# Another order for the opening of a conditional-mixing and routed low-rank FFN kernel: tile 0's attention columns by a product of their own, all W_base transposes ahead of the first mix

## The chip, the cores and the metric

The kernel runs on one core of a Trainium2 chip. The metric is the time of one execution on the device in microseconds, the median of several runs. Its engines are TensorE (PE; its weight loads are PEld), VectorE (DVE), ScalarE (ACT), GpSimd (POOL) and SyncE (SP), which only issues DMAs here.

## What is computed

x is 128 samples of 32 channels by 512. Each sample's 32x32 channel mixing matrix is a blend of eight, with weights (attention) that a small two-layer network makes of the sample's condition. The mixed rows y go through a 512x512 layer W_base, and a low-rank path (rank 16, eight experts, softmax routing), and are added to x:

```python
h = gelu(cond @ W0 + b0); h = gelu(h @ W1 + b1)
att = softmax(h @ W2 + b2)                                 # (128, 8)
y = einsum('boi,bih->boh', einsum('bk,koi->boi', att, weight), x) + (att @ bias_k)[:, :, None]
result = y @ W_base.T + b_base
ax = y @ A_w.T                                             # (.., 16)
probs = softmax(y @ router_w.T)                            # (.., 8)
mixed = einsum('bseq,bse->bsq', einsum('bsr,erq->bseq', ax, cores), probs)
out = x + result + mixed @ B_w.T * 2.0
```

## The kernel before

The 4096 rows of x are 32 tiles of 128 rows, four samples to a tile. A tile (g, j) is number 8g + j. All engines run their own program, written out in order by hand, and meet in semaphores; no scheduler moves anything. So the order of the code in each engine's block is the order of its queue, and a waiting instruction holds up all behind it on its engine.

*The opening* makes what all tiles need. TensorE transposes the condition (L469), multiplies by W0 (L473), W1 (L481), W2 (L485, the logits), with gelu on ScalarE between them (L611, L616). VectorE and ScalarE make the softmax: clog (L767), its maximum (L769), the exponentials cexp (L618, which needs a table load first), 1/sum (L772). From these VectorE makes att_t (L774), 128x256, the attention of each sample placed in the column of its tile, and att_s (L777). TensorE multiplies att_t by a selection matrix (L495): attcol, for all 32 tiles, the eight weights of each row's sample. ScalarE copies it to SBUF (L624). For tile 0 VectorE then makes term0 = kwrep * attcol (L785), the sum over the eight (L788), and the block matrix ablk (L790), 128x128. For all other tiles GpSimd does the same (`mixing_matrix`, L346 to L366), ahead by four tiles. kwrep (L476, L613) is the eight weight matrices, repeated for the rows of a tile.

Beside this, W_base is transposed on TensorE in four blocks `transposes_w(0)` to `(3)` (L461), each into one PSUM bank; ScalarE takes the high part of each (`high_w`, L600), VectorE the low part (`low_w`, L684 into WT_l). A_w and router_w likewise (arT, L489, L621). High and low together make a float32 product of three passes in the float32r form. `sum_w` adds up rows of W_base: blocks 0 and 1 on VectorE (L742), 2 and 3 on ScalarE (L636). kbblk (L759) with attm (L498) gives the bias columns (L511, L512), and L509 a row of sums.

*A tile* is then: `mix` (L409), four float32 matmuls of x by ablk, in eight records, which give y transposed; `high_yT` on ScalarE (L580) and `low_yT` on VectorE (L684 into yT_l); `product` (L427), half 0 with 12 matmuls of 280 columns, half 1 with 12 of 256; the softmax of the routing on VectorE and ScalarE; `z_transpose` (L436), `core_product` (L440) and `tail` (L448) for the low-rank path; and the sum with x (`final`, L729). In `step(g, j)` TensorE does product half 0 of tile t, the core product of t - 1, the mix of t + 2, and half 1 of t with the tail of t - 1 inside. The mixes of tiles 0 and 1 stand ahead of the steps. In step 0, the transposes of B_w (`transposes_bw`, L520) stand behind half 0; they write into the last bank of W_base and so wait for the four `low_w`:

```python
518:                 pe.wait_ge(wT_l_ok, O // P)
```

`keep_busy(n)` (L456) puts n transposes of the identity, whose result nobody reads, into TensorE's queue. The table WARM says how many at each place: ahead of the condition 9, then 3, 1 and 2 along the small network, 5 ahead of L495, 4 ahead of the first mix.

Of the kernel before, what the change touches and what calls it, by code (L numbers as in the profile page):

```python
# [11 lines left out]
P = 128  # L12
GROUP = 8

WARM = {"start": 9, "condT": 3, "h1": 1, "h2": 2, "clog": 5, "wide": 4, "ablk": 8}


def adaln_ffn(nc, x, cond, W0, b0, W1, b1, W2, b2, weight, bias_k, W_base, b_base, A_w, B_w,
# [27 lines left out]
    with ExitStack() as ctx:  # L46
        def sb(name, shape, dt=F32):
            return ctx.enter_context(nc.sbuf_tensor(name, shape, dt))
# [4 lines left out]
        def sem(name):  # L53
            return ctx.enter_context(nc.semaphore(name))
# [27 lines left out]
        att_t = sb("att_t", [P, TILES, KC])  # L82
        att_s = sb("att_s", [P, SPT, KC])
# [23 lines left out]
        scrap = sb("scrap", [P, 2, D])  # L107
# [28 lines left out]
        attcol_ps = pq[:, 1, 0:TILES * KC]  # L136
        arT = px[:, 0:DC * SM]
# [41 lines left out]
        crinv_ok, att_t_ok, att_s_ok = sem("crinv_ok"), sem("att_t_ok"), sem("att_s_ok")  # L179
# [53 lines left out]
        def is_tile(g, j, t):  # L233

            return isinstance(g, int) and tile_of(g, j) == t
# [86 lines left out]
        def _(pool):  # L322
# [7 lines left out]
            pool.dma_start(bb_row[:], b_base.unsqueeze(0)).then_inc(ld_bb, 16)  # L330
# [13 lines left out]
            pool.wait_ge(bb_l_ok, 1)  # L344

# [50 lines left out]
        def _(pe):  # L396
            def mix(g, j):

                t = tile_of(g, j)
                pe.wait_ge(ld_x[j], 16 * (g + 1))  # L400
                if not is_tile(g, j, 1):
                    wait_past(pe, yT_l_ok, t - 1)
                if first(g, j):
                    pe.wait_ge(ablk0_ok, 1)
                else:
                    pe.wait_ge(ablk_ok, t)
                moving = ablk[:, j % ABUFS].rearrange("p s o -> p (s o)")
# [80 lines left out]
            for k in range(DC):  # L488
                last = pe.transpose(arT[:, k * SM:(k + 1) * SM], ar_sb[:, k * P:(k + 1) * P], ident[0:SM, 0:SM])  # L489
            last.then_inc(arT_ps, 1)  # L490
            keep_busy(WARM["clog"])
            pe.wait_ge(sel_ok, 1)
            pe.wait_ge(kwrep_ok, 1)
            pe.wait_ge(att_t_ok, 1)
            pe.matmul(attcol_ps, sel[:].rearrange("p s i -> p (s i)"), att_t[:].rearrange("p t k -> p (t k)"),  # L495
                      start=True, stop=True).then_inc(attcol_ps_ok, 1)
            pe.wait_ge(att_s_ok, 1)
            pe.matmul(attm_ps, att_s[:].rearrange("p s k -> p (s k)"), tmask[:],  # L498
                      start=True, stop=True).then_inc(attm_ps_ok, 1)
            transposes_w(1)  # L500
            keep_busy(WARM["wide"])
            pe.wait_ge(arT_l_ok, 1)
            mix(0, 0)
            transposes_w(2)
            transposes_w(3)
# [8 lines left out]
            mix(0, 1)  # L514
# [8 lines left out]
            def column_sums():  # L523

                pe.wait_ge(wsum_d_ok, 2)
                pe.wait_ge(wsum_act_ok, 2)
                pe.transpose(wsumT, wsum_col[:], ident[:]).then_inc(wsum_ps, 1)

            def step(g, j):
                r = back(g, j, 1)  # L530
                if first(*r):
                    pe.wait_ge(wsum_l_ok, 1)
                    pe.wait_ge(yT_l_ok, 1)
                product(g, j, 0)
# [42 lines left out]
        def _(act):  # L577
# [19 lines left out]
            def high_w(c):  # L597
# [8 lines left out]
            act.dma_start(b2_bc[:], b2.unsqueeze(0).to_broadcast([P, KC])).then_inc(ld_b2, 16)  # L606
            act.wait_ge(one_set, 1)
# [4 lines left out]
            act.wait_ge(kwrep_ps_ok, 1)  # L612
            act.activation(kwrep[:].rearrange("p k o -> p (k o)"), kwrep_ps, ACT.Copy).then_inc(kwrep_ok, 1)  # L613
# [8 lines left out]
                           ACT.Copy).then_inc(arT_h_ok, 1)  # L622
            act.wait_ge(attcol_ps_ok, 1)
# [3 lines left out]
            high_w(1)  # L627
# [3 lines left out]
            high_yT(0, 1)  # L631

            def sum_w(c):

                act.wait_ge(ld_wb[c], 16)
                act.activation(scrap[:, c % 2], Wb_sb[:, c, :], ACT.Copy,  # L636
                               accum_out=wsum_col[:, c:c + 1]).then_inc(wsum_act_ok, 1)

            sum_w(2)
# [42 lines left out]
        def _(dve):  # L682
# [56 lines left out]
            def sum_w(c):  # L739
# [17 lines left out]
            dve.wait_ge(ld_kb, 16)  # L757
            dve.wait_ge(masks_ok, 3)
            dve.tensor_tensor(kbblk[:], kbrep[:].unsqueeze(1).to_broadcast([SK, SPT, CH]),  # L759
                              skmask[:].unsqueeze(2).to_broadcast([SK, SPT, CH]), ALU.mult).then_inc(kbblk_ok, 1)  # L760
            dve.wait_ge(ld_ar, 32)
            dve.tensor_reduce(wsum_a[:], ar_sb[:], AX_X, ALU.add).then_inc(wsum_a_ok, 1)
            sum_w(0)
# [6 lines left out]
            sum_w(1)  # L770
# [3 lines left out]
            dve.scalar_tensor_tensor(out=att_t[:], in0=cexp[:].unsqueeze(1).to_broadcast([P, TILES, KC]),  # L774
                                     scalar=crinv[:, 0:1], in1=tmask[:].unsqueeze(2).to_broadcast([P, TILES, KC]),
                                     op0=ALU.mult, op1=ALU.mult).then_inc(att_t_ok, 1)
# [3 lines left out]
            low_w(0)  # L780
            dve.wait_ge(arT_h_ok, 1)
            low(WT_l[:, :, 0, OH:OH + SM], arT.rearrange("p (c s) -> p c s", c=DC),
                WT_h[:, :, 0, OH:OH + SM]).then_inc(arT_l_ok, 1)
            dve.wait_ge(attcol_ok, 1)
            dve.tensor_tensor(term0[:], kwrep[:], attcol[:, 0, :].unsqueeze(2).to_broadcast([P, KC, CH]),  # L785
# [20 lines left out]
            low_yT(0, 1)  # L806
# [10 lines left out]
            def step(g, j):  # L817
# [51 lines left out]
```

## Time and profile before

| | us |
|---|---|
| median of 3 runs | 165.05 |
| lowest and highest | 164.45, 167.1 |
| the profiled execution, its own time | 165.82 |
| its span (first to last instruction) | 162.8 |
| TensorE busy | 157.6 (97% of the span) |
| VectorE, ScalarE, GpSimd busy | 90.5, 58.6, 80.3 |

The profile is of one execution. In the timeline, a row is one instruction or several alike in sequence: start, length in us from the first start to the last end, engine, line, operation, what it writes and reads, the number of records, and the idle time before it with what ended it. Matmuls are pipelined and their ends are modelled, so one reads TensorE by the starts: from one row's start to the next one's. A float32 matmul is two records.

### The profile page before, as it was taken

Reading aid. Unit: us, or ns where it says so; the run is one execution under the profiler, and the core shown is the slowest. Engines: PE = TensorE matmul, PEld = TensorE weight load, DVE = VectorE, ACT = ScalarE, POOL = GpSimd, SP = SyncE. Lnnn points to the kernel's source line nnn. Section 1 sums busy time; section 2 is a strip of 40 time slices with the busy share of each in tenths; the row PEclk is TensorE's granted clock in tenths of the full one; section 3 lists DMA queues with packets and bytes.
Section 4 is the critical chain, followed back from the end, with each engine's and each line's share of the span. In section 5 each row is a group of like instructions: output and inputs, shape, how many; then the busy total and the mean of one; then the engine's idle time right before and its main releaser. Section 6 shows DMA issues by size and latency. Waiting matters only on the chain.

```text
span 162.8 us, 3839 instructions
## 1 busy us (share of the span) xinstructions
PE 157.6 (97%) x1252; PEld 154.0 (95%) x1252; DVE 90.5 (56%) x257; ACT 58.6 (36%) x183; POOL 80.3 (49%) x204
## 2 busy tenths in 40 slices
PE   6999999999999999999999999999999999999991
PEld 6778999999999999999999999999999999999990
DVE  2375756666555555556666555555556666555552
ACT  3544663333333323333333333323333333333230
POOL 7648878855545555555455455555555543000000
PEclk9999999999999999999999999999999999999998
DMA  3870027323433333333333344333323331111113
GB/s 68 284 246 0 9 75 264 120 98 106 131 133 129 129 129 127 103 106 119 114 93 125 129 129 129 129 129 124 113 94 120 105 106 51 64 68 64 64 64 129
DMA packets 11593, 18.39 MB, mean 113 GB/s; under 512 B 2194, under 2 KB 2962, under 8 KB 11580
## 3 DMA queue, kind: packets, MB, share of 16 engines
q1 hardware_dynamic: 10812, 18.12, 33.3%
q0 software_dynamic: 192, 0.10, 0.3%
q8 instruction: 7, 0.11, 0.3%
q10 hardware_dynamic: 576, 0.01, 0.2%
q14 instruction: 6, 0.05, 0.1%
HBM read 9.77 MB, written 8.39 MB: 112 GB/s over the span
## 4 chain that ended last, share of the span: by engine, by line
PE 96%; DVE 1%; issue 1%; POOL 0%; ACT 0%; DVEq 0%; POOLq 0%; ACTq 0%
PE pm L427 57%; PE px L409 17%; PE pm L448 5%; PE pz L440 4%; PE pq L456 3%; PE pz L436 2%; PE pm L461 2%; PE pq L427 1%; PE pq L409 1%; PE pq L495 1%; PE pz L481 0%; PE pz L473 0%; PE pz L485 0%; PE px L489 0%; DVE out_sb L729 0%
## 5 line engine op out<-in xcount | busy, mean ns | idle before, releaser
L427 PE MATMUL pm<-WT_h,yT_h 128*128 128x280 f32 (+1 forms) x248 | 76.5, 308 | 0.0
L427 PE MATMUL pm<-WT_l,yT_h 128*128 128x280 f32 (+1 forms) x248 | 71.1, 287 | 0.0
L427 PE MATMUL pm<-WT_h,yT_l 128*128 128x280 f32 (+1 forms) x248 | 71.0, 286 | 0.0
L427 PEld LDWEIGHTS pm<-WT_h,yT_h 128*128 128x128 f32 x248 | 47.0, 189 | 0.1
L427 PEld LDWEIGHTS pm<-WT_l,yT_h 128*128 128x128 f32 x248 | 47.1, 190 | 0.0
L427 PEld LDWEIGHTS pm<-WT_h,yT_l 128*128 128x128 f32 x248 | 46.8, 189 | 0.0
L373 POOL CAST tail_s<-bias_rows 3x128 fp32r<-3x128 f32 (+1 forms) x32 | 9.3, 291 | 54.0 <-PE pm L448 53.7
L409 PE MATMUL px<-ablk,x_sb 128*128 128x128 f32 x248 | 33.2, 277 | 0.0
L695 DVE SCALAR_TENSOR_TENSOR small<-wsum_s,aggb_col,pm 128x24 f32<-128x24 f32 x31 | 7.4, 240 | 45.2 <-PE pm L427 45.1
L409 PEld LDWEIGHTS px<-ablk,x_sb 128*128 128x128 f32 x248 | 30.5, 194 | 0.4 <-issue 0.4
L595 ACT ACTIVATE tail_s<-pz 96x128 fp32r<-96x128 f32 x31 | 8.5, 274 | 46.4 <-PE pz L440 46.4
L729 DVE TENSOR_TENSOR out_sb<-pm,x_sb 128x512 f32<-128x512 f32 x31 | 21.4, 692 | 3.4 <-PE pm L448 1.8
L352 POOL TENSOR_TENSOR term<-kwrep,attcol 128x256 f32<-128x256 f32 x31 | 19.3, 623 | 8.1 <-POOL tail_s L373 4.0
L684 DVE TENSOR_TENSOR yT_l<-px,yT_h 128x512 fp32r<-128x512 f32 (+1 forms) x32 | 21.2, 665 | 1.7 <-ACT yT_h L580 1.7
L590 ACT ACTIVATE zT<-pz 128x128 f32<-128x128 f32 x31 | 8.6, 277 | 35.3 <-PE pz L436 35.3
L580 ACT ACTIVATE yT_h<-px 128x512 fp32r<-128x512 f32 x31 | 18.5, 597 | 5.5 <-PE px L409 4.1
L356 POOL TENSOR_TENSOR term<-term 128x128 f32<-128x128 f32 x31 | 14.3, 461 | 2.4
L365 POOL TENSOR_TENSOR ablk<-term,bmask 128x128 f32<-128x128 f32 x31 | 12.4, 400 | 3.1 <-POOL term L362 1.3
L707 DVE SCALAR_TENSOR_TENSOR z<-small,rinv,eprob 128x128 f32<-128x128 f32 x32 | 11.6, 361 | 3.2
L448 PE MATMUL pm<-tail_w,tail_s 128*128 128x256 f32 x62 | 12.4, 281 | 0.0
L440 PE MATMUL pz<-zT,core 128*96 128x128 f32 x62 | 11.8, 271 | 0.0
L359 POOL TENSOR_TENSOR term<-term 128x64 f32<-128x64 f32 x31 | 10.0, 322 | 2.4
(122 smaller groups left out, 151.6 us busy)
## 6 DMA issues: line engine op xcount, KB each, us to landing
x_sb<-in_x_dram SPq DMA_DIRECT2D x32, 256.0 KB, 2.7
out_dram<-out_sb SPq DMA_DIRECT2D x31, 256.0 KB, 2.0
Wb_sb<-in_L_ffn_W_base_dram SPq DMA_DIRECT2D x4, 256.0 KB, 4.4
out_dram<-out_sb SPq DMA_DIRECT2D x2, 128.0 KB, 1.8
W_sb<-in_L_cond_W_dram SPq DMA_DIRECT2D x2, 64.0 KB, 2.6
cond_sb<-in_cond_dram SPq DMA_DIRECT2D x1, 64.0 KB, 2.2
bias_rows<-aggb_hl SPq DMA_DIRECT2D x3, 16.0 KB, 2.2
tail_w<-wsum_hl SPq DMA_DIRECT2D x3, 2.0 KB
```

Source lines behind the costliest of these rows:

```text
L352: pool.tensor_tensor(term[:], kwrep[:], attcol[:, bass.ds(m, 1), :].rearrange("p t k -> p (t k)").unsqueeze(2) .to_broadcast([P, KC, CH]), ...
L356: pool.tensor_tensor(flat[:, 0:4 * CH], flat[:, 0:4 * CH], flat[:, 4 * CH:8 * CH], ALU.add).then_inc(half_ok, 1)
L359: pool.tensor_tensor(flat[:, 0:2 * CH], flat[:, 0:2 * CH], flat[:, 2 * CH:4 * CH], ALU.add).then_inc(quarter_ok, 1)
L365: pool.tensor_tensor(ablk[:, j % ABUFS], term[:, 0:1, :].to_broadcast([P, SPT, CH]), bmask[:].unsqueeze(2).to_broadcast([P, SPT, CH]), ALU ...
L409: last = pe.matmul(yT_bank(g, j)[:, k * P:(k + 1) * P], x_sb[:, j, k * P:(k + 1) * P], moving, start=True, stop=True)
L427: last = pe.matmul(pm_of(g, j)[:, half, 0:COLS[half]], s[:, j % YBUFS, k, :], w[:, k, half, 0:COLS[half]], start=(k == 0 and n == 0), stop ...
L440: pe.matmul(pmT(g, j), core3[:], zT[:], start=True, stop=True).then_inc(mT_ps, 1)
L448: pe.matmul(pm_of(g, j)[:, half, 0:OH], tail_s[:, par, :], tail_w[:, half * OH:(half + 1) * OH], start=False, stop=True, skip_group_check= ...
L580: act.activation(yT_h[:, j % YBUFS].rearrange("p c t -> p (c t)"), yT_bank(g, j), ACT.Copy).then_inc(yT_h_ok, 1)
L684: return dve.tensor_tensor(out_, whole, high.bitcast(F32), ALU.subtract)
L707: dve.scalar_tensor_tensor(out=z[:], in0=small[:, 0:R].unsqueeze(1).to_broadcast([P, E, R]), scalar=rinv[:, 0:1], in1=eprob[:].unsqueeze(2 ...
L729: dve.tensor_tensor(out_sb[:, j, :].rearrange("p (h o) -> p h o", h=2), pm_of(g, j)[:, :, 0:OH], x_sb[:, j, :].rearrange("p (h o) -> p h o ...
```

## The change

A small product of tile 0 alone, attcol0 (att, 128x8), takes the place of L495 in tile 0's chain; VectorE reads it from PSUM. att_t for all tiles is made by GpSimd, and its product, attcol, stands later. `transposes_w(1)`, `(2)` and `(3)` stand ahead of the first mix, and tile 1's mix, with its high and low parts, moves into step 0, behind the first product. On VectorE the tile 0 chain is ahead of low_w(0); kbblk and one sum move back, and kwrep's copy comes over from ScalarE. Block 1's sum goes to ScalarE, b_base's load to ScalarE's queue. The numbers of fillers change. In the diff, hunks that only declare tiles and semaphores are left out.

```diff
-WARM = {"start": 9, "condT": 3, "h1": 1, "h2": 2, "clog": 5, "wide": 4, "ablk": 8}
+WARM = {"start": 9, "condT": 3, "h1": 2, "h2": 4, "att": 2, "ablk": 3, "y0": 4}
...
+        attcol0_ps = pz[:, 2 * P + TILES:2 * P + TILES + KC]
...
-            pool.dma_start(bb_row[:], b_base.unsqueeze(0)).then_inc(ld_bb, 16)
...
+            pool.wait_ge(bb_l_ok, 1)
             pool.wait_ge(masks_ok, 2)
+            pool.wait_ge(att_ok, 1)
+            pool.tensor_tensor(att_t[:], att[:].unsqueeze(1).to_broadcast([P, TILES, KC]),
+                               tmask[:].unsqueeze(2).to_broadcast([P, TILES, KC]), ALU.mult).then_inc(att_t_ok, 1)
+            pool.wait_ge(att_t_ok, 1)
...
-                if not is_tile(g, j, 1):
+                if is_tile(g, j, 2):
+                    pe.wait_ge(y0_l_ok, 2)
+                elif not is_tile(g, j, 1):
                     wait_past(pe, yT_l_ok, t - 1)
...
-            keep_busy(WARM["clog"])
+            transposes_w(1)
+            keep_busy(WARM["att"])
             pe.wait_ge(sel_ok, 1)
             pe.wait_ge(kwrep_ok, 1)
+            pe.wait_ge(att_ok, 1)
+            pe.matmul(attcol0_ps, sel[0:SPT].rearrange("p s i -> p (s i)"), att[0:SPT, :],
+                      start=True, stop=True).then_inc(attcol0_ps_ok, 1)
+            transposes_w(2)
             pe.wait_ge(att_t_ok, 1)
             pe.matmul(attcol_ps, sel[:].rearrange("p s i -> p (s i)"), att_t[:].rearrange("p t k -> p (t k)"),
                       start=True, stop=True).then_inc(attcol_ps_ok, 1)
+            transposes_w(3)
             pe.wait_ge(att_s_ok, 1)
+            pe.wait_ge(term0_ok, 1)
             pe.matmul(attm_ps, att_s[:].rearrange("p s k -> p (s k)"), tmask[:],
                       start=True, stop=True).then_inc(attm_ps_ok, 1)
-            transposes_w(1)
-            keep_busy(WARM["wide"])
+            keep_busy(WARM["ablk"])
             pe.wait_ge(arT_l_ok, 1)
             mix(0, 0)
-            transposes_w(2)
-            transposes_w(3)
...
-            mix(0, 1)
+            keep_busy(WARM["y0"])
...
-                pe.wait_ge(wsum_d_ok, 2)
-                pe.wait_ge(wsum_act_ok, 2)
+                pe.wait_ge(wsum_d_ok, 1)
+                pe.wait_ge(wsum_act_ok, 3)
...
+                if first(g, j):
+                    mix(0, 1)
                 mix(*ahead(g, j, 2))
...
+            act.dma_start(bb_row[:], b_base.unsqueeze(0)).then_inc(ld_bb, 16)
...
-            act.wait_ge(kwrep_ps_ok, 1)
-            act.activation(kwrep[:].rearrange("p k o -> p (k o)"), kwrep_ps, ACT.Copy).then_inc(kwrep_ok, 1)
...
+            high_w(1)
             act.wait_ge(attcol_ps_ok, 1)
...
-            high_w(1)
             high_yT(0, 0)
             high_w(2)
             high_w(3)
-            high_yT(0, 1)
...
+            sum_w(1)
             sum_w(2)
...
                 if first(g, j):
+                    high_yT(0, 1)
                     act.wait_ge(wsum_ps, 1)
...
-            dve.wait_ge(ld_kb, 16)
-            dve.wait_ge(masks_ok, 3)
-            dve.tensor_tensor(kbblk[:], kbrep[:].unsqueeze(1).to_broadcast([SK, SPT, CH]),
-                              skmask[:].unsqueeze(2).to_broadcast([SK, SPT, CH]), ALU.mult).then_inc(kbblk_ok, 1)
+            dve.wait_ge(kwrep_ps_ok, 1)
+            dve.tensor_copy(kwrep[:].rearrange("p k o -> p (k o)"), kwrep_ps).then_inc(kwrep_ok, 1)
...
-            sum_w(0)
...
-            sum_w(1)
+            sum_w(0)
...
-            dve.scalar_tensor_tensor(out=att_t[:], in0=cexp[:].unsqueeze(1).to_broadcast([P, TILES, KC]),
-                                     scalar=crinv[:, 0:1], in1=tmask[:].unsqueeze(2).to_broadcast([P, TILES, KC]),
-                                     op0=ALU.mult, op1=ALU.mult).then_inc(att_t_ok, 1)
+            dve.tensor_scalar(att[:], cexp[:], crinv[:, 0:1], None, ALU.mult).then_inc(att_ok, 1)
...
-            low_w(0)
-            dve.wait_ge(arT_h_ok, 1)
-            low(WT_l[:, :, 0, OH:OH + SM], arT.rearrange("p (c s) -> p c s", c=DC),
-                WT_h[:, :, 0, OH:OH + SM]).then_inc(arT_l_ok, 1)
-            dve.wait_ge(attcol_ok, 1)
-            dve.tensor_tensor(term0[:], kwrep[:], attcol[:, 0, :].unsqueeze(2).to_broadcast([P, KC, CH]),
+            dve.wait_ge(attcol0_ps_ok, 1)
+            dve.tensor_tensor(term0[:], kwrep[:], attcol0_ps.unsqueeze(2).to_broadcast([P, KC, CH]),
                               ALU.mult).then_inc(term0_ok, 1)
...
+            low_w(0)
+            dve.wait_ge(arT_h_ok, 1)
+            low(WT_l[:, :, 0, OH:OH + SM], arT.rearrange("p (c s) -> p c s", c=DC),
+                WT_h[:, :, 0, OH:OH + SM]).then_inc(arT_l_ok, 1)
             low_w(1)
...
             low_w(2)
             low_w(3)
-            low_yT(0, 1)
...
+                if first(g, j):
+                    low_yT(0, 1)
                 low_yT(*ahead(g, j, 2))
```

TensorE's queue from the A_w and router_w transposes (into px from ar_sb) to the first mix (px from ablk and x_sb), before:

```order
L489 MATMUL px<-ident,ar_sb 128x24 x4
L456 MATMUL pq<-ident 128x128 x5
L495 MATMUL pq<-att_t,sel 128x256
L498 MATMUL pz<-tmask,att_s 32x32
L461 MATMUL pm<-ident,Wb_sb 128x128 x4
L456 MATMUL pq<-ident 128x128 x4
L409 MATMUL px<-ablk,x_sb 128x128 x4
L461 MATMUL pm<-ident,Wb_sb 128x128 x8
```

and now, where L463 are the fillers, L468 the W_base blocks, L503 attcol0, L507 attcol, L512 attm and L416 the mix:

```order
L496 MATMUL px<-ident,ar_sb 128x24 x4
L468 MATMUL pm<-ident,Wb_sb 128x128 x4
L463 MATMUL pq<-ident 128x128 x2
L503 MATMUL pz<-att,sel 128x8
L468 MATMUL pm<-ident,Wb_sb 128x128 x4
L507 MATMUL pq<-att_t,sel 128x256
L468 MATMUL pm<-ident,Wb_sb 128x128 x4
L512 MATMUL pz<-tmask,att_s 32x32
L463 MATMUL pq<-ident 128x128 x3
L416 MATMUL px<-ablk,x_sb 128x128 x4
```

Eight of the W_base transposes moved from behind the mix to ahead of it, the other four from behind the attention product to ahead of it, and the attention product lost its place to attcol0.

TensorE's queue around the end of the first tile's product half 0 (its last row stands first), before:

```order
L427 MATMUL pm<-WT_h,yT_l 128x280
L520 MATMUL pm<-ident,Bw_sb 16x128 x4
L409 MATMUL px<-ablk,x_sb 128x128 x4
L527 MATMUL pm<-ident,wsum_col 4x128
L427 MATMUL pm<-WT_h,yT_h 128x256
```

and now:

```order
L434 MATMUL pm<-WT_h,yT_l 128x280
L531 MATMUL pm<-ident,Bw_sb 16x128 x4
L416 MATMUL pq<-ablk,x_sb 128x128 x4
L416 MATMUL px<-ablk,x_sb 128x128 x4
L538 MATMUL pm<-ident,wsum_col 4x128
```

The mix into pq is tile 1's; it stood ahead of the whole product before.

VectorE's queue from the low parts of tile 0's y (yT_l from px) on, before:

```order
L684 TENSOR_TENSOR yT_l<-px,yT_h 128x256 x2
L799 COPY wsum_s<-pz 128x24
L800 COPY aggb_col<-pz 128x32
L801 CAST aggb_hl<-pz 32x128
L684 TENSOR_TENSOR aggb_hl<-pz,aggb_hl 32x128
L684 TENSOR_TENSOR WT_l<-pm,WT_h 128x4x128 x2
L684 TENSOR_TENSOR yT_l<-pq,yT_h 128x512
L695 SCALAR_TENSOR_TENSOR small<-wsum_s,aggb_col,pm 128x24
```

and now, with WT_l x2 the low parts of W_base's blocks 2 and 3:

```order
L697 TENSOR_TENSOR yT_l<-px,yT_h 128x256 x2
L811 COPY wsum_s<-pz 128x24
L812 COPY aggb_col<-pz 128x32
L813 CAST aggb_hl<-pz 32x128
L697 TENSOR_TENSOR aggb_hl<-pz,aggb_hl 32x128
L697 TENSOR_TENSOR WT_l<-pm,WT_h 128x4x128 x2
L708 SCALAR_TENSOR_TENSOR small<-wsum_s,aggb_col,pm 128x24
L712 TENSOR_REDUCE nmax<-small 128x1
L697 TENSOR_TENSOR wsum_hl<-pm,wsum_hl 4x128
L717 RECIPROCAL rinv<-esum 128x1
L720 SCALAR_TENSOR_TENSOR z<-small,rinv,eprob 128x128
L697 TENSOR_TENSOR yT_l<-pq,yT_h 128x512
```

Tile 1's low part (yT_l from pq) moved behind tile 0's routing; the low parts of W_base's last two blocks kept their place.

## Rows read from the trace of the kernel before

**Rows 1.** The page: shares of the chain that ended last, by engine.

```profile
PE 96%; DVE 1%; issue 1%; POOL 0%; ACT 0%; DVEq 0%; POOLq 0%; ACTq 0%
```

**Rows 2.** Timeline of TensorE, 6 to 18 us.

```profile
6.36 0.64 PE L456 MATMUL pq<-ident 128*128 128x128 f32 x2
7.18 0.56 PE L485 MATMUL pz<-W_sb,h2T 128*128 128x8 f32 x2 [0.18 <-ACT h2T L616]
7.59 1.09 PE L461 MATMUL pm<-ident,Wb_sb 128*128 128x128 f32 x4
8.62 0.62 PE L489 MATMUL px<-ident,ar_sb 24*128 24x24 f32 x4
9.17 1.33 PE L456 MATMUL pq<-ident 128*128 128x128 f32 x5
10.29 1.12 PE L495 MATMUL pq<-att_t,sel 128*128 128x256 f32 x2
...
11.59 1.12 PE L461 MATMUL pm<-ident,Wb_sb 128*128 128x128 f32 x4
12.49 1.06 PE L456 MATMUL pq<-ident 128*128 128x128 f32 x4
13.59 1.52 PE L409 MATMUL px<-ablk,x_sb 128*128 128x128 f32 x8
14.95 1.04 PE L461 MATMUL pm<-ident,Wb_sb 128*128 128x128 f32 x8
15.92 0.40 PE L509 MATMUL pz<-ident,wsum_a 24*128 24x24 f32 x2
...
16.80 1.16 PE L409 MATMUL pq<-ablk,x_sb 128*128 128x128 f32 x8
17.72 0.37 PE L427 MATMUL pm<-WT_h,yT_h 128*128 128x280 f32 x1
```

**Rows 3.** Busy times of the stretch 1.6 to 14 us, with the granted clock.

```profile
1.60:14.00 12.40, 12.18 (x51) 9.69 (x52) 7.43 (x22) 5.95 (x13) 8.25 (x15) 1.00 0.65 196
```

**Rows 4.** Timeline of VectorE, 8 to 22 us.

```profile
8.37 0.14 DVE L767 TENSOR_TENSOR clog<-pz,b_bc 128x8 f32<-128x8 f32 x1
...
9.41 0.66 DVE L774 SCALAR_TENSOR_TENSOR att_t<-cexp,crinv,tmask 128x256 f32<-128x256 f32 x1
...
11.86 0.43 DVE L785 TENSOR_TENSOR term<-kwrep,attcol 128x256 f32<-128x256 f32 x1 [0.86 <-ACT attcol L624]
...
12.95 0.49 DVE L790 TENSOR_TENSOR ablk<-mixed,bmask 128x128 f32<-128x128 f32 x1
...
15.78 0.76 DVE L684 TENSOR_TENSOR yT_l<-px,yT_h 128x256 fp32r<-128x256 f32 x2 [1.72 <-ACT yT_h L580]
16.98 0.18 DVE L799 COPY wsum_s<-pz 128x24 f32<-128x24 f32 x1 [0.44 <-PE pz L512]
...
17.69 1.27 DVE L684 TENSOR_TENSOR WT_l<-pm,WT_h 128x512 fp32r<-128x512 f32 x2
...
21.94 0.68 DVE L684 TENSOR_TENSOR yT_l<-px,yT_h 128x512 fp32r<-128x512 f32 x1
```

**Rows 5.** Timeline of TensorE, 19 to 23 us.

```profile
19.35 0.60 PE L520 MATMUL pm<-ident,Bw_sb 128*16 128x128 f32 x4
...
20.71 0.36 PE L427 MATMUL pm<-WT_h,yT_h 128*128 128x256 f32 x1
...
22.29 0.37 PE L427 MATMUL pm<-WT_h,yT_h 128*128 128x280 f32 x1
```

**Rows 6.** Timeline of ScalarE, 7 to 9 us.

```profile
7.05 1.28 ACT L618 ACT_TABLE_LOAD   x1
8.75 0.30 ACT L618 ACTIVATE cexp<-clog,cnmax 128x8 f32<-128x8 f32 x1 [0.41 <-DVE cnmax L769]
```

**Rows 7.** Timeline of GpSimd, 12 to 15 us: the first steps of two tiles' ablk.

```profile
12.00 0.76 POOL L352 TENSOR_TENSOR term<-kwrep,attcol 128x256 f32<-128x256 f32 x1 [2.22 <-ACT attcol L624]
...
14.59 0.62 POOL L352 TENSOR_TENSOR term<-kwrep,attcol 128x256 f32<-128x256 f32 x1
```

More of the change, by code:

```diff
@@ L82, in adaln_ffn @@
         att_t = sb("att_t", [P, TILES, KC])
+        att = sb("att", [P, KC])
         att_s = sb("att_s", [P, SPT, KC])
@@ L106, in adaln_ffn @@
         wsum_s = sb("wsum_s", [P, SM])
-        scrap = sb("scrap", [P, 2, D])
+        scrap = sb("scrap", [P, O // P, D])
         wsum_col = sb("wsum_col", [P, O // P])
@@ L178, in adaln_ffn @@
         clog_ps, clog_ok, cnmax_ok, cexp_ok = sem("clog_ps"), sem("clog_ok"), sem("cnmax_ok"), sem("cexp_ok")
-        crinv_ok, att_t_ok, att_s_ok = sem("crinv_ok"), sem("att_t_ok"), sem("att_s_ok")
+        crinv_ok, att_ok, att_t_ok, att_s_ok = sem("crinv_ok"), sem("att_ok"), sem("att_t_ok"), sem("att_s_ok")
+        attcol0_ps_ok = sem("attcol0_ps_ok")
         attcol_ps_ok, attcol_ok, attm_ps_ok, attm_ok = (
@@ L343, in _ @@
                                ALU.subtract).then_inc(bb_l_ok, 1)
-            pool.wait_ge(bb_l_ok, 1)
             def mixing_matrix(g, j):
@@ L630, in _ @@
             high_w(3)
-            high_yT(0, 1)
             def sum_w(c):
                 act.wait_ge(ld_wb[c], 16)
-                act.activation(scrap[:, c % 2], Wb_sb[:, c, :], ACT.Copy,
+                act.activation(scrap[:, c], Wb_sb[:, c, :], ACT.Copy,
                                accum_out=wsum_col[:, c:c + 1]).then_inc(wsum_act_ok, 1)
+            sum_w(1)
             sum_w(2)
@@ L791, in _ @@
                               bmask[:].unsqueeze(2).to_broadcast([P, SPT, CH]), ALU.mult).then_inc(ablk0_ok, 1)
+            low_w(0)
+            dve.wait_ge(arT_h_ok, 1)
+            low(WT_l[:, :, 0, OH:OH + SM], arT.rearrange("p (c s) -> p c s", c=DC),
+                WT_h[:, :, 0, OH:OH + SM]).then_inc(arT_l_ok, 1)
             low_w(1)
+            dve.wait_ge(ld_kb, 16)
+            dve.wait_ge(masks_ok, 3)
+            dve.tensor_tensor(kbblk[:], kbrep[:].unsqueeze(1).to_broadcast([SK, SPT, CH]),
+                              skmask[:].unsqueeze(2).to_broadcast([SK, SPT, CH]), ALU.mult).then_inc(kbblk_ok, 1)
             dve.wait_ge(yT_h_ok, 1)
```

## The prediction

> **What bounds the kernel now.** I read the page first, for what the end hangs on: the chain that ended last is TensorE for 96% of the span [rows 1]. Behind the first product TensorE goes from matmul to matmul, so only two things can move the time: when the first products start, and gaps that the change opens among them. The change touches nothing behind the second tile. So I read next the timeline of TensorE up to the first product [rows 2], for the distance between the start of one piece and the next, which is what a piece costs the queue. L485 starts at 7.18, the attention product L495 at 10.29, the first mix L409 at 13.59, the first output product L427 at 17.72.
>
> The distances also tell the clock. Four transposes of W_base took 0.90 us at 11.59 (next piece 12.49) and eight took 0.97 us at 14.95 (next 15.92): 0.225 us each, then 0.121 [rows 2]. One form at two prices a factor of near two apart means 1.2 GHz up to some point inside the first mix (13.59 to 14.95, itself 1.36 us where the same mix took 0.92 us at 16.80) and 2.4 GHz behind it. The column of the granted clock reads 1.00 for 1.6 to 14.0 us all the same [rows 3]; durations and column disagree, and I go by the durations, as they are what the queue pays. The Trainium skill ("TensorE: Matmul & The Clock Gate", Seeing it yourself) warns that clock events in a trace can be unreliable; the trace agrees, by these rows.
>
> Then I read VectorE [rows 4], as it makes what TensorE waits for, then ScalarE and GpSimd [rows 6, 7]. Up to 17.7 us TensorE is nearly without a gap, but much of it is filler: 15 identity transposes behind the first nine, which the change makes 18.
>
> **The change part by part**, on the profiled execution's clock.
>
> *Ahead of the logits.* Fillers behind h1 and h2 go from 1 and 2 to 2 and 4. The two at 6.36 were followed by a wait until 7.18; four at 0.22 end at 7.24. So L485 is at 7.25: +0.07. They fill waits.
>
> *The attention chain itself.* VectorE took the logits only at 8.37, behind sums that now stand later. It can take them at 7.87, but the exponential needs its table, loaded from 7.05 for 1.28 us [rows 6]: it starts at 8.38 and not 8.75. The small att (128x8) is then ready at about 9.2, where att_t (9.41 and 0.66 long [rows 4]) was ready at 10.07. Its duration isn't in the trace: 0.18 (L799, 128x24) to 0.66 us (att_t) are the bounds, and I take 0.18, the row of about its size. No end of this reaches the path, since TensorE comes to attcol0 later than any of them:
>
> TensorE from 7.25: to the next piece 0.42 (as 7.18 to 7.59), W(0) 1.03, A_w/router 0.55, W(1) now here 0.90, two fillers 0.43 [rows 2]. attcol0 starts at about 10.6. L495 started at 10.29. The shorter chain is thus not what TensorE waits for; its own queue is. attcol0 is a 128x8 product as L485, 0.42. Then W(2) 0.90, attcol and attm 1.30 (10.29 to 11.59), W(3) 0.90, three fillers 0.6: the first mix starts at 14.7 against 13.59, +1.1. That is W(2) and W(3) at the low clock, 1.80, attcol0 0.42 and the 0.07, less four fillers (0.88), less the wait before the mix (0.2) and 0.1 for the last filler, at the high clock.
>
> Is its input there? VectorE starts term0 at attcol0's end, 11.2, and takes as long as now, 11.86 to 13.44, so 12.8; then low_w(0), 0.63 as in the 17.69 row, and the small A_w part, at most as much, so 14.1 at the latest [rows 4]. The term now reads attcol0 from PSUM: between 0.38 (a half of the 15.78 row, from PSUM) and 0.66 us (att_t) by other rows 256 wide, and I keep the 0.43 of its own row. All of it is ahead of the mix. GpSimd makes att_t from 9.3 in 0.66 to 0.76 us [rows 4, 7], done near 10.0, needed at 11.9. Its late start on the other tiles is hidden: tile 1's ablk was begun at 12.00, 1.71 behind L495, and now 1.71 behind 11.92, at 13.6, with 2.6 us for one (12.00 to 14.59 [rows 7]), so tile 1 is there at 16.2 and tile 2 at 18.8; their mixes now stand at 19.6 and 20.5.
>
> *Mix to product.* The mix runs wholly at the high clock, 0.90 for 1.36, ends its slot at 15.6. The eight transposes behind it (0.97) are gone. The three small products take 0.89 (15.92 to 16.80), four fillers 0.45. The product can start at 17.05. Its low part comes from VectorE 0.83 us behind the mix (14.95 to 15.78), so 16.42, first half 0.38: ready at 16.8, hidden. So 17.05 to 17.1 against 17.72: -0.65, with tile 1's mix (0.92) no longer ahead of it.
>
> *What is late next.* The product takes 1.63 (17.72 to 19.35) and ends its slot at 18.73. Behind it stand the B_w transposes, which reuse a bank and wait for low_w(3). VectorE: 16.42, two halves 0.76, small copies 0.71 (16.98 to 17.69), low_w(2) and (3) 1.27 [rows 4]. That is 19.15. Before, the mix of tile 1 covered this; now TensorE waits 0.44. Then 1.36 for B_w, tile 2's mix and the column sums (19.35 to 20.71 [rows 5]) and 0.89 for tile 1's mix: the second half product starts at 21.41 against 20.71, +0.70.
>
> From there VectorE's rows shift by 0.70. The slot in which it made tile 2's yT_l, 21.94, is now at 22.64 and holds tile 1's, 0.68 long, ready at 23.35. TensorE wants it at 22.29 + 0.70 = 22.99. Another wait, 0.38. The second tile's product starts at 23.38 against 22.29: **+1.09**. ScalarE has one more sum ahead of tile 0's exponentials; these wait for VectorE behind low_w(3) anyway, so it hides. The three small rows that SP sends behind wsum_l shift by 0.7, their user by 1.1. Behind this the order is as before.
>
> *Edits at nothing.* bb_row's load on ScalarE's queue delays the first table load, which waits for h1 afterwards; if it did not, the whole chain to L485 would be later by up to that DMA's half microsecond. It takes a slot from GpSimd's queue. kwrep on VectorE falls into the wait that kbblk's load made; its cover is that VectorE is free until 7.87. kbblk stands behind low_w(1), needed at 15.7; low_w(1) ends by 14.8.
>
> Sum: 165.82 (span 162.8 and 3.0 outside it) plus 1.09 is 166.9. The median of the runs is 165.05, 0.77 under the profiled one, so the forecast is **166.1 us**, no difference that can be told: a measurement of this kernel tells about 2%, 3.3 us.
>
> **The clock.** The largest unknown is when the clock rises. The runs of before lie 2.65 us apart with one program. I read that as a rise that doesn't come at the same place each time. A microsecond of TensorE's time at the low clock costs about half of it (0.225 against 0.121).
>
> The Trainium skill (same page, What's actually happening) has the low clock as the default, and activity as what releases it. By that rule an order with other work in it can bring the rise ahead or put it off; the trace agrees that the low clock comes first, has one rise, and can't decide the rest.
>
> **The rivals.**
>
> *The clock rises early.* Three more transposes stand before 7.6 us, in what was idle time. If the rise came there, TensorE's queue would no longer be the bound and the shorter chain would count: att 9.2, term0 9.7, ablk of tile 0 11.3, low parts 12.15, mix 12.2 for 14.7, at 0.9; low part of y at 13.95, VectorE's 2.74 behind it gives the B_w transposes at 16.7 for 19.17: 2.45 less, 163.7 us. For it: the stream is tighter before 7.6. Against it: the fillers of 9.17 to 10.29 still ran at the low clock (0.224 each), though TensorE had been at work since 1.6.
>
> *The clock rises late.* Between 9.3 and 11.9 the changed queue has transposes and the small attcol0 where before stood L495, which comes 1.6 us later. If the rise comes only near 17.8, the mix takes 1.75 (near twice the 0.92 of 16.80) instead of 0.9, and VectorE's chain behind it is 0.85 later: 167.0 us, slower than before by 1.2%. If it stays low through the first product as well, 12 matmuls cost another 1.6 us: 168.6. It passes the 2% (168.4) from a rise behind about 20 us.
>
> *The two waits don't bite*, because ScalarE or VectorE pull ahead, or the B_w part waits less: 0.82 less, 165.3 us. Against it: both follow from rows of durations that hardly vary.
>
> **How the numbers follow.** My forecast 0.42, its own range 165.5 to 166.8; early rise 0.27; late rise 0.23; no waits 0.08. The range is to reach both clock cases: from 163.4 (early rise, 0.3 off) to 167.8 (the late rise, half way to its second step). Faster by over 2% (under 161.7) would need more than the whole of the early case: 0.02. Slower by over 2% is the second step of the late case, about a fifth of it: 0.05. The rest, 0.93, is within.
>
> **What would show it.** In the profile after: L485's row at 7.2 to 7.3; the small product at 10.5 to 10.7 without a wait before it; the transposes of W(2), W(3) at 0.225 each, not 0.12; the first mix at 14.7 with no wait for ablk; the product at 17.1; a gap of 0.4 us before the B_w transposes, released by VectorE's WT_l; a second one before tile 1's product, released by yT_l; from there 1.1 us later than before. It is wrong if the transposes of W(1) to W(3) already run at 0.11 to 0.12 us, or if the mix is at 0.21 per matmul half, which are the early and the late case.

## The result, and the profile after

The changed kernel takes 162.91 us in the median (162.57 to 163.29, 14 runs), the kernel before 164.5 us (163.47 to 167.1, 14 runs). The ratio, taken without runs more than 1.5% above the fastest of their kernel, is 0.9922, with a 95% interval of 0.9898 to 0.9947: 0.8% faster, clear of chance. I had forecast 166.1 us and a range from 163.4. The profiled execution took 162.6 us with a span of 160.7 against 165.82 and 162.8.

Timeline of TensorE in the kernel after, where L463 are the fillers, L468 the W_base blocks, L503 attcol0, L507 attcol, L416 the mixes, L434 the products, L531 the B_w transposes:

```profile
6.61 0.36 PE L492 MATMUL pz<-W_sb,h2T 128*128 128x8 f32 x2 [0.17 <-ACT h2T L628]
6.82 0.64 PE L468 MATMUL pm<-ident,Wb_sb 128*128 128x128 f32 x4
...
7.75 0.66 PE L468 MATMUL pm<-ident,Wb_sb 128*128 128x128 f32 x4
...
8.78 0.35 PE L503 MATMUL pz<-att,sel 4*128 4x8 f32 x2 [0.16 <-DVE att L784]
9.06 0.66 PE L468 MATMUL pm<-ident,Wb_sb 128*128 128x128 f32 x4
9.56 0.63 PE L507 MATMUL pq<-att_t,sel 128*128 128x256 f32 x2
10.02 0.60 PE L468 MATMUL pm<-ident,Wb_sb 128*128 128x128 f32 x4
...
11.38 1.16 PE L416 MATMUL px<-ablk,x_sb 128*128 128x128 f32 x8
...
13.78 0.37 PE L434 MATMUL pm<-WT_h,yT_h 128*128 128x280 f32 x1
...
15.98 0.60 PE L531 MATMUL pm<-ident,Bw_sb 128*16 128x128 f32 x4 [0.42 <-DVE WT_l L697]
...
20.30 0.37 PE L434 MATMUL pm<-WT_h,yT_h 128*128 128x280 f32 x1 [0.28 <-DVE yT_l L697]
```

Read it against [rows 2, 5]. A W_base block costs about 0.5 us to the next piece (9.06 to 9.56), not 0.90: the high clock is there already. The first mix starts at 11.38 (13.59 before), the first product at 13.78 (17.72), tile 1's product at 20.30 (22.29), 1.99 us ahead. The span is 2.1 us shorter. Both waits that I forecast are in it, 0.42 and 0.28 us, with the releasers I named.

Timeline of VectorE in the kernel after, from the logits to the low part of tile 1's y:

```profile
7.08 0.17 DVE L777 TENSOR_TENSOR clog<-pz,b_bc 128x8 f32<-128x8 f32 x1 [0.88 <-PE pz L492]
...
8.40 0.23 DVE L784 TENSOR_SCALAR att<-cexp,crinv 128x8 f32<-128x8 f32 x1
...
9.17 0.42 DVE L789 TENSOR_TENSOR term<-kwrep,pz 128x256 f32<-128x256 f32 x1 [0.38 <-PE pz L503]
...
10.26 0.29 DVE L794 TENSOR_TENSOR ablk<-mixed,bmask 128x128 f32<-128x128 f32 x1
10.47 0.69 DVE L697 TENSOR_TENSOR WT_l<-pm,WT_h 128x512 fp32r<-128x512 f32 x1
11.07 0.25 DVE L697 TENSOR_TENSOR WT_l<-px,WT_h 128x96 fp32r<-128x96 f32 x1
...
13.20 0.76 DVE L697 TENSOR_TENSOR yT_l<-px,yT_h 128x256 fp32r<-128x256 f32 x2 [1.10 <-ACT yT_h L593]
...
14.57 1.27 DVE L697 TENSOR_TENSOR WT_l<-pm,WT_h 128x512 fp32r<-128x512 f32 x2
...
19.47 0.68 DVE L697 TENSOR_TENSOR yT_l<-pq,yT_h 128x512 fp32r<-128x512 f32 x1
```

and of ScalarE, where the exponentials wait for their table:

```profile
6.48 1.28 ACT L630 ACT_TABLE_LOAD   x1
7.78 0.30 ACT L630 ACTIVATE cexp<-clog,cnmax 128x8 f32<-128x8 f32 x1
```

VectorE now waits for the logits (0.88 us); before it was late for them, at 8.37 [rows 4]. Reading attcol0 from PSUM costs nothing that shows: the term takes 0.42 us, 0.43 before. At the high clock TensorE in turn waits for att, if only for 0.16 us, and the first mix starts at 11.38, just behind the small A_w part on VectorE (11.07 and 0.25 long). So the bound ahead of the mix is now a chain through other engines: the exponentials' table load on ScalarE, then att, the small product, and on VectorE the term, ablk, low_w(0) and the A_w part.

The clock had risen between 4.4 and 4.8 us, in a stretch where TensorE's queue was still the same in both kernels. The product by W0 (L473 before, L480 after) takes 0.56 us to the next piece before and 0.33 after, here before first:

```profile
4.42 0.77 PE L473 MATMUL pz<-condT,W_sb 128*128 128x128 f32 x2
4.98 0.64 PE L476 MATMUL pq<-ident,kw 128*128 128x128 f32 x2
...
4.43 0.50 PE L480 MATMUL pz<-condT,W_sb 128*128 128x128 f32 x2
4.76 0.38 PE L483 MATMUL pq<-ident,kw 128*128 128x128 f32 x2
```

So TensorE ran at another clock before its own order differed at all, and the whole difference of the two profiled executions can't be read as the effect of the change. That is what the experiments had to take apart.

### The profile page after: what moved, and what is told of

Same layout as the page of the kernel before. It is cut to its first block, busy times and chain, and to the rows that moved or that the text cites. A ratio compares the mean times of both kernels' runs of the same rounds, so it can differ in the third digit from the quotient of the medians.

```text
span 160.7 us, 3852 instructions
## 1 busy us (share of the span) xinstructions
PE 154.4 (96%) x1257; PEld 151.4 (94%) x1257; DVE 89.4 (56%) x257; ACT 58.9 (37%) x184; POOL 80.5 (50%) x204
## 4 chain that ended last, share of the span: by engine, by line
PE 90%; DVE 5%; ACT 2%; issue 1%; POOL 0%; DVEq 0%; POOLq 0%; ACTq 0%
PE pm L434 56%; PE px L416 17%; PE pm L455 5%; PE pz L447 4%; PE pz L443 2%; PE pq L463 2%; PE pq L434 1%; DVE WT_l L697 1%; DVE yT_l L697 1%; ACT L630 1%; PE pq L416 1%; DVE mixed L792 0%; ACT yT_h L593 0%; PE pm L531 0%; DVE out_sb L742 0%
## 5 line engine op out<-in xcount | busy, mean ns | idle before, releaser
L434 PE MATMUL pm<-WT_h,yT_h 128*128 128x280 f32 (+1 forms) x248 | 76.4, 308 | 0.3 <-DVE yT_l L697 0.3
L434 PE MATMUL pm<-WT_l,yT_h 128*128 128x280 f32 (+1 forms) x248 | 71.1, 287 | 0.0
L434 PE MATMUL pm<-WT_h,yT_l 128*128 128x280 f32 (+1 forms) x248 | 71.0, 286 | 0.0
L434 PEld LDWEIGHTS pm<-WT_h,yT_h 128*128 128x128 f32 x248 | 47.0, 190 | 0.5 <-issue 0.5
L434 PEld LDWEIGHTS pm<-WT_l,yT_h 128*128 128x128 f32 x248 | 47.1, 190 | 0.0
L434 PEld LDWEIGHTS pm<-WT_h,yT_l 128*128 128x128 f32 x248 | 46.8, 189 | 0.0
L416 PE MATMUL px<-ablk,x_sb 128*128 128x128 f32 x248 | 32.8, 275 | 0.1
L416 PEld LDWEIGHTS px<-ablk,x_sb 128*128 128x128 f32 x248 | 30.1, 192 | 0.3 <-DVE WT_l L697 0.3
```

The source lines that it names most:

```text
L434: last = pe.matmul(pm_of(g, j)[:, half, 0:COLS[half]], s[:, j % YBUFS, k, :], w[:, k, half, 0:COLS[half]], start=(k == 0 and n == 0), stop ...
```

## The experiments

**Where the clock stands in the kernel before.** a1 is the kernel before, unedited.

> The kernel before, unchanged, for a second look at where TensorE's clock rises. Theory C (the clock): the profiled execution of before, in which transposes cost 0.225 us up to 14 us, is a late one of many; here the rise may stand elsewhere, the runs spread over 1 us or more, median about 164.5, and a profile with an early rise has the first product at about 16.5 and not 17.7. Theory V (VectorE's order): clog starts at 8.4 here whatever the clock does, since it is queued behind kbblk, whose load lands at 6.95.

164.36 us, 163.64 to 166.04. Its stretches, with the granted clock as third number from the right:

```profile
7.00:10.40 3.40, 2.10 (x16) 1.72 (x17) 3.33 (x10) 2.33 (x6) 1.86 (x2) 1.00 1.06 371
10.50:13.80 3.30, 3.26 (x14) 2.27 (x13) 2.61 (x6) 1.05 (x3) 1.79 (x4) 0.50 0.15 55
14.00:18.00 4.00, 4.00 (x34) 3.59 (x33) 2.14 (x8) 1.98 (x4) 3.37 (x9) 1.00 0.00 0
```

and of its TensorE's timeline:

```profile
8.31 0.76 PE L456 MATMUL pq<-ident 128*128 128x128 f32 x5
10.19 0.93 PE L495 MATMUL pq<-att_t,sel 128*128 128x256 f32 x2 [1.12 <-DVE att_t L774]
...
12.21 1.06 PE L456 MATMUL pq<-ident 128*128 128x128 f32 x4
13.31 1.40 PE L409 MATMUL px<-ablk,x_sb 128*128 128x128 f32 x8
```

The same program has another clock here: high from 7 us, half (1.2 GHz) from 10.5 to 13.8, high again. It fell after TensorE had waited 1.12 us for att_t, a wait that the low clock had hidden [rows 2]. Whether the wait is the cause, this profile alone doesn't show. Such a fall shows in a run's mean granted clock: 0.984 here. Of 94 runs of the kernel before that were made with these experiments, 38 had a mean of 0.99 or less; their median span is 162.5 us, that of the other 56 161.7. A rise that is only late doesn't show in that number (the execution of [rows 2] has 0.995), so those are to be looked for among the longer of the 56, of which nine have spans of 162.7 to 163.0.

**My sum, at my clock.** a3 is the changed kernel with fewer early fillers:

```diff
-WARM = {"start": 9, "condT": 3, "h1": 2, "h2": 4, "att": 2, "ablk": 3, "y0": 4}
+WARM = {"start": 9, "condT": 3, "h1": 1, "h2": 2, "att": 2, "ablk": 3, "y0": 4}
```

> After with before's fillers behind h1 and h2 (1 and 2). Theory C: late rises come back, 164 us and a spread over 1.5 us. Theory V: 162.9 us and a narrow spread as after.

163.0 us in the median; eight of ten runs at 162.7 to 163.2, two at 165.8. The profile is of one of the two, with the low clock up to the mix, as in [rows 2]:

```profile
10.65 0.59 PE L503 MATMUL pz<-att,sel 4*128 4x8 f32 x2
11.17 1.11 PE L468 MATMUL pm<-ident,Wb_sb 128*128 128x128 f32 x4
...
14.69 1.06 PE L416 MATMUL px<-ablk,x_sb 128*128 128x128 f32 x8
...
16.98 0.37 PE L434 MATMUL pm<-WT_h,yT_h 128*128 128x280 f32 x1
...
19.20 0.60 PE L531 MATMUL pm<-ident,Bw_sb 128*16 128x128 f32 x4 [0.42 <-DVE WT_l L697]
...
23.51 0.37 PE L434 MATMUL pm<-WT_h,yT_h 128*128 128x280 f32 x1 [0.28 <-DVE yT_l L697]
```

I had written 10.6, 14.7, 17.1, 19.17 and 23.38. The span is 163.9, 1.1 us over the 162.8 of before at the same clock, where my sum was +1.09. It is one execution of each, and a3 has three fillers fewer, for which my sum had +0.07; with that taken off, the end is 0.2 us later than I wrote. So at the low clock the change does cost about what I worked out. Only, most runs are not there. The two late rises may come from the three missing fillers. The changed kernel has none in 20 runs, which two in ten doesn't set apart; over all the kernels here the same is seen more clearly. With 1 and 2 fillers behind h1 and h2, runs that are long at a clock above 0.99 are nine of 94 (before), three of 12 (b3) and two of ten (a3). With 2 and 4 there is none in 24 runs of before's order (a2, c4) and none in 54 of the changed one (the changed kernel, a4, b1, c2, c3). That speaks for these fillers, but it is read from spans, not from profiles, and leaves out b2 and b4, whose spans at the high clock are near 162.8 anyway.

**The clock alone.** a2 gives the kernel before the new early fillers (`"h1": 2, "h2": 4`); c4 fillers at the waits as well:

```diff
-WARM = {"start": 9, "condT": 3, "h1": 1, "h2": 2, "clog": 5, "wide": 4, "ablk": 8}
+WARM = {"start": 9, "condT": 3, "h1": 2, "h2": 4, "clog": 13, "wide": 8, "ablk": 8}
```

> Before with the fillers behind h1 and h2 as after has them (2 and 4 for 1 and 2), nothing else. Theory C: the denser stream before 7.6 us brings an early rise in nearly every run, 163.5 us with a spread under 1 us, 0.6% under before. Theory V: nothing, 164.5 us and before's spread.

> Before with more fillers where its TensorE waits at the high clock: 13 for 5 ahead of the attention product, 8 for 4 ahead of the first mix, and 2 and 4 behind h1 and h2. If TensorE's wait of 1.1 us for att_t is what lets the clock fall back in the runs of before with a clock of 0.99, these go: 163.7 us with nearly no run at 0.99 or below. At the low clock the fillers cost up to 12 x 0.21, so a run with a late rise is at 166 or more. Rival: the fall-backs have nothing to do with that wait, a third of the runs stays at 0.99.

a2: 163.71 us, ratio to before 0.9971 (0.9941 to 1.0001), two of 12 runs at a clock of 0.99 or less. c4: 163.67 us, ratio 0.9944 (0.992 to 0.9968), none of 12, all but one between 163.42 and 163.83. With 38 of 94, twelve in a row without is no luck. c4 moves no work of the kernel, so what it gains isn't the schedule. Which of its fillers do it isn't told apart: the early ones alone, in a2, leave two of 12. The waits themselves are still there in c4's list of TensorE's waits, shorter than in a2's, which stands first:

```profile
PE pq L495 <- DVE att_t L774: 1.1, 1, 1.1
PE px L409 <- DVE ablk L790: 1.0, 1, 1.0
...
PE pq L495 <- DVE att_t L774: 0.7, 1, 0.7
PE px L409 <- DVE ablk L790: 0.5, 1, 0.5
```

The clock stays high through both of a2's waits in its profile (granted 1.00 from 7 to 18 us). So a wait of this length isn't enough by itself to make it fall.

Of the 1.5 us between the medians on one chip (164.47 before, 162.96 for the changed kernel in c1), some 0.8 is what c4 gains too, and the rest, 163.67 to 162.96, is the schedule; no run of c1 is as long as c4's shortest. The spans of the runs with a clock above 0.99 say the same of the schedule: 161.7 before, 161.0 after. Of c4's gain not all is the clock. By the means of these runs c4 is 1.2 us under before, 0.8 in the span and 0.35 outside it. Outside the span, 23 of the 94 runs of before have 2.5 us or more, and no run of c4 or of the changed kernel has; what lies there isn't shown.

> The changed kernel again, unchanged, beside the next one on the same chip: 162.9 us, spans 160.6 to 161.3, with no run whose mean granted clock is at 0.99 or below. Should one run have its rise only at 14 us, it lasts about 165.8, as two of ten did with two and one fewer fillers.

c1: 162.96 us, spans 160.7 to 161.3, no clock under 0.996, and no late rise.

**The W_base blocks back.** b1 is the changed kernel with `transposes_w(1)` behind attm, `(2)` and `(3)` behind the first mix (and ScalarE's high part of block 1 behind its copy of attm):

```diff
-            transposes_w(1)
             keep_busy(WARM["att"])
...
-            transposes_w(2)
...
-            transposes_w(3)
...
+            transposes_w(1)
             keep_busy(WARM["ablk"])
             pe.wait_ge(arT_l_ok, 1)
             mix(0, 0)
+            transposes_w(2)
+            transposes_w(3)
```

> After with the W_base transposes back where before has them: block 1 behind attm, blocks 2 and 3 behind the first mix (and ScalarE's high part of block 1 behind attm's copy). With an early clock the blocks fill waits of TensorE ahead of the mix (8 x 0.11), so this loses what they filled: the mix starts no earlier than now by more than 0.1 (it waits for the arT low part at 11.3), and 0.97 comes behind it: +0.5 to +0.9 us, 163.6. Rival (my prediction's term, at the low clock they cost 1.8 ahead of the mix): with them back the mix starts 1 us earlier, and the time falls under 162.9.

164.94 us, where I expected 163.6. Five runs at 163.4 to 163.7 and a clock of 1.0 (0.7 over the changed kernel, within what I expected), seven at 164.9 or more and 0.99 or less. My prediction held these moves for its largest loss, 1.80 us; they are a gain, at the high clock of about 0.7. In TensorE's waits the block's place is empty:

```profile
PE pz L502 <- DVE att L784: 0.6, 1, 0.6
PE pq L505 <- POOL att_t L388: 0.3, 1, 0.3
```

**VectorE's order.** b2 puts kbblk and block 0's sum back ahead of the logits in the changed kernel; b3 moves only these later, in the kernel before (kbblk and block 1's sum behind low_w(1), block 0's sum behind cnmax). b2's edit:

```diff
+            dve.wait_ge(ld_kb, 16)
+            dve.wait_ge(masks_ok, 3)
+            dve.tensor_tensor(kbblk[:], kbrep[:].unsqueeze(1).to_broadcast([SK, SPT, CH]),
+                              skmask[:].unsqueeze(2).to_broadcast([SK, SPT, CH]), ALU.mult).then_inc(kbblk_ok, 1)
             dve.wait_ge(kwrep_ps_ok, 1)
...
+            sum_w(0)
             dve.wait_ge(ld_b2, 16)
```

> After with VectorE's late work back ahead of the logits: kbblk (with its wait for a load that lands at 6.95) ahead of kwrep's copy, the sum of block 0 ahead of clog. Theory V: clog at about 8.8 for 7.08, the whole chain to the first mix 1.3 to 1.7 us later, 164.3 us. Theory C: the clock is as early as in after, TensorE's queue bounds the opening, and the time stays within 0.4 of 162.9.

> Before with only VectorE's order changed: kbblk and block 1's sum behind low_w(1), block 0's sum behind cnmax. kwrep stays on ScalarE, the attention product as before. Theory V: clog about 1 us earlier where the clock is early, 163.5 us median, 1.0 under before. Theory C: no change, 164.5.

b2: 166.0 us, ratio to before 1.0055 (1.0014 to 1.0096). The logits are taken at 9.54, and TensorE waits for att:

```profile
9.54 0.14 DVE L782 TENSOR_TENSOR clog<-pz,b_bc 128x8 f32<-128x8 f32 x1
...
PE pz L503 <- DVE att L788: 2.0, 1, 2.0
```

Seven of 12 runs have the lower clock (164.0 to 165.2 us of span); the others are at 162.8 but for one. So this order costs 1.8 us of span at the high clock, and falls of the clock besides. It is not quite before's order: kwrep's copy, which was ScalarE's before, stays on VectorE, and kbblk takes 1.28 us here for 0.28 in a1, so the logits are taken 1.2 us later than before took them (8.37). The 1.8 us is therefore more than the changed order alone. I had expected 164.3, without the falls. b3: 163.73 us, but a ratio of 0.9988 (0.9955 to 1.0022): not told from before, against the 1.0 us that I expected. In its profile TensorE's waits are

```profile
PE px L409 <- DVE ablk L785: 1.0, 1, 1.0
PE pq L495 <- DVE att_t L769: 0.7, 1, 0.7
```

Its mix starts at 12.65 against 13.03 in a2's profile, with the logits taken 0.7 us earlier: with attcol's long way still in it the chain gains little from earlier logits. No run of b3 has a clock of 0.99 or less, though its waits are longer than b1's; three of the 12 are the long ones at a clock above 0.99.

**Without attcol0.** b4 takes tile 0's weights from attcol again, in the changed kernel:

```diff
-            pe.matmul(attcol0_ps, sel[0:SPT].rearrange("p s i -> p (s i)"), att[0:SPT, :],
-                      start=True, stop=True).then_inc(attcol0_ps_ok, 1)
...
-            dve.wait_ge(attcol0_ps_ok, 1)
-            dve.tensor_tensor(term0[:], kwrep[:], attcol0_ps.unsqueeze(2).to_broadcast([P, KC, CH]),
+            dve.wait_ge(attcol_ok, 1)
+            dve.tensor_tensor(term0[:], kwrep[:], attcol[:, 0, :].unsqueeze(2).to_broadcast([P, KC, CH]),
```

> After without the small product: tile 0's term comes from attcol in SBUF as before, so att, GpSimd's att_t, the product for all tiles and ScalarE's copy (0.63 + 0.65 + 0.4 by after's rows) stand in tile 0's chain. term0 starts at 10.65 for 9.17, the mix 1.4 us later: 164.2 us. Rival: TensorE's queue ahead of the mix hides it: within 0.4 of 162.9.

165.71 us, ratio to before 1.0046 (1.0004 to 1.0088). TensorE's timeline:

```profile
11.55 0.22 PE L510 MATMUL pz<-tmask,att_s 128*32 128x32 f32 x2 [0.59 <-DVE term L787]
11.71 0.55 PE L463 MATMUL pq<-ident 128*128 128x128 f32 x3
13.38 0.82 PE L416 MATMUL px<-ablk,x_sb 128*128 128x128 f32 x5 [1.13 <-DVE WT_l L695]
```

The mix starts at 13.38. In c1's profile, whose clock rises nearly as late as here, it starts at 11.79, so 1.6 us is the cost, near the 1.4 that I expected; against the 11.38 of the first profile it would be 2.0, of which the earlier clock has a part. TensorE also still waits for att here ahead of `transposes_w(2)`, though these transposes don't need it: 0.28 us. Runs at the high clock have spans of 162.6 to 162.9 (1.8 over), eight of 12 the lower clock. The parts don't add up one by one: without any one of three the rest gives nothing or less, since each missing piece opens a wait in TensorE's queue.

**The late fillers.** c3 sets "att", "ablk" and "y0" to 0.

> After without its nine late fillers (two ahead of attcol0, three ahead of the first mix, four ahead of the first product). They stand where TensorE waits anyway. If it is only real work in the chain's waits that keeps the clock up, nothing changes: 162.9. If fillers are needed too, part of the runs have a clock at 0.99 and come 1 us later, median 163.5 or more.

163.04 us, one of ten runs at 0.986, the others 162.9 to 163.9. So the nine late fillers aren't what keeps the clock up; whether they add anything can't be told from this.

**Tile 1's mix back.** a4, and c2 with the same code: the two waits of tile 0 and 1 are the one loss that my prediction and the trace share.

```diff
-            keep_busy(WARM["y0"])
+            mix(0, 1)
...
-                if first(g, j):
-                    mix(0, 1)
```

and likewise for the high part on ScalarE and the low part on VectorE, behind high_w(3) and low_w(3).

> After with tile 1's mix, its high and its low part back ahead of the steps, in the place of the four fillers ahead of the first product. The waits that I priced (0.44 before the B_w transposes, 0.38 before tile 1's product; 0.5 and 0.35 in the trace of after) go, and the fillers' 0.45: 161.6 us, 0.8% under after. Rival: the mix ahead of the product puts off all behind it by its own 0.9 us and the waits turn up elsewhere: 162.9 or more.

> The kernel with tile 1's mix ahead of the first product again, for more runs than the six of the first time: spans 159.5 to 160.1, 162.0 us, 0.5% under after on the same chip. If the first six were a lucky draw of the clock, its median comes within 0.2% of after's.

a4: 162.14 us, ratio to before 0.9878 (0.9827 to 0.9929), six runs. c2: 162.59 us, ratio 0.9872 (0.9831 to 0.9913), six runs. I had expected 161.6 and 162.0. The spans are 159.5 to 160.1 in eleven of twelve, 161.1 in one, against 160.6 to 161.3 of the changed kernel. In a4's timeline the waits are gone:

```profile
13.73 1.16 PE L414 MATMUL pq<-ablk,x_sb 128*128 128x128 f32 x8
14.64 0.38 PE L432 MATMUL pm<-WT_h,yT_h 128*128 128x280 f32 x1
...
16.36 0.60 PE L529 MATMUL pm<-ident,Bw_sb 128*16 128x128 f32 x4
...
19.50 0.37 PE L432 MATMUL pm<-WT_h,yT_h 128*128 128x280 f32 x1
```

The execution of the changed kernel with the same clock is c1's (first mix at 11.79, a4's at 11.76):

```profile
14.19 0.37 PE L434 MATMUL pm<-WT_h,yT_h 128*128 128x280 f32 x1
...
20.71 0.36 PE L434 MATMUL pm<-WT_h,yT_h 128*128 128x280 f32 x1 [0.28 <-DVE yT_l L697]
```

Beside it a4's first product starts 0.45 us later, tile 1's 1.21 earlier. By its span a4 beats both kernels, the changed one by 1.2 us. By the whole time it is 0.4 us under the changed kernel on the same chip (162.59 to 162.96), less than I expected, as in four of the twelve runs 3.2 to 3.4 us lie outside the span, where most have 1.9 to 2.2. What lies there I can't say.

## Why the prediction was wrong, point by point

- *The clock, the step that failed.* I read the low clock up to the mix from one execution [rows 2] and worked every piece ahead of the mix at 0.225 us a transpose. In the profile after, a transpose costs about 0.125 us there, and the mix starts at 11.38 for my 14.7. As the execution of a3 shows, the working is right at that clock, to 0.2 us at the end. But such an execution is the exception in both kernels: the span says so of about nine in 94 runs of before. I gave the early rise 0.27; it is the usual case of the changed kernel, in 20 of 20 runs by their spans.
- *Ahead of the mix.* The terms 1.80 for W(2) and W(3) and 0.42 for attcol0 are a cost only while TensorE's queue is full. At the high clock the same pieces fill TensorE's waits for the chain; moving them back costs 0.7 us of span and lets the clock fall.
- *"The shorter chain is thus not what TensorE waits for."* Wrong by the same step. Without attcol0 the span is 1.8 us longer; with the sums, kbblk and kwrep's copy all ahead of the logits on VectorE, 1.8 us too.
- *The early case as I priced it,* 163.7 us, was 0.8 us too high. It put the mix at 12.2, which the profile has at 11.38: I had kept the logits at 7.25, while at a high clock from 4.5 us on the small network is done 0.6 us earlier too, and with it the table load that the exponentials wait for. Its mechanism was right: the mix starts behind VectorE's low parts. And I set the gain against a median of before whose runs are themselves mostly at the high clock.
- *What I missed altogether:* that the clock may fall again. It does in 38 of 94 runs of before and in none of the 20 of after. No rival of mine had it. What makes it fall isn't settled: falls came in 22 of 36 runs of b1, b2 and b4, whose missing pieces open waits in TensorE's queue, but in none of b3, whose waits of 1.0 and 0.7 us are longer than b1's 0.6 and 0.3.
- *The two waits.* Priced 0.44 and 0.38; the trace has 0.42 and 0.28. Right, and at the high clock as at the low.
- *A slip in the sum.* From the mix at 14.7, the terms 0.90, 0.89 and 0.45 give 16.94 for the product, and I wrote 17.05. a3's execution has 16.98.
- *The edits at nothing.* Right: no wait for att_t, for the other tiles' ablk or for the moved load shows ahead of tile 1's product.
- *The 3.0 us outside the span* are 1.9 in the profile of after: 1.1 of the 3.2 us between the two profiled executions are no work of an engine.

The Trainium skill ("TensorE: Matmul & The Clock Gate", What's actually happening) has the low clock as the default and activity as what lifts it. The runs agree that the low clock comes first: every profile here opens with transposes at about 0.22 us (nine in the 1.98 us from 1.55 to 3.53). They agree with the rest in part. The fuller queues have no fall in 12 runs of c4 and 20 of the changed kernel, against 38 of 94; but TensorE was busy 12.18 of 12.40 us in the execution of before [rows 3], and the rise came only near 14.4. I had cited it and kept it for a side case.

## What to carry to other kernels

Before pricing an opening of some 15 us, find out at which clock it usually runs: look at several executions, or at the granted clock and span of each run, as one profile shows one clock. A piece of work moved ahead on TensorE costs its length where the queue is full and nothing where the queue waits, and the clock decides which of the two it is; work the sum at both. Where TensorE waits for a chain of other engines, real work from later in the queue fills the wait and is gone from behind it, which a filler is not: the changed kernel is 0.7 us under c4. Shorter waits and fuller queues went with fewer falls of the clock here, though not in every kernel.

## What the runs showed of the hardware

- One program: the clock rose near 14.4 us in one execution of before and near 7 us in another, to fall to 1.2 GHz at 10.5 and rise at 13.9. In the changed kernel it rose near 4.5 in one and near 6.1 in another. What sets the moment of the first rise wasn't found; with more fillers behind h1 and h2 none of 78 runs has the span of a late rise, with fewer 14 of 116 do.
- A mean granted clock near 1.00 doesn't exclude a late rise: the column reads 1.00 for the stretch ahead of the first rise, in which a transpose takes twice its time [rows 2, 3].
- Fillers in a wait cost nothing that shows: c4 has eight more of them ahead of the attention product, four ahead of the mix and three along the small network, and was 0.6% faster.
